# Root of a finished block behind the first key, scatters at the end of a step with two position buffers, and a last pass with own buffers per block

## What was changed

Mixing: the root of the finished block is taken behind the first key instead of the third, and its shift is multiplied inside the first quotient, ahead of the division. The eight scatters of a block stand together at the end of GpSimd's step, with two position buffers and two semaphores. Last pass: eight buffers, all loads issued ahead of all stores, sixteen transfers with the four tokens of a partition in one contiguous piece; the loop is unrolled, the normalizing product goes from VectorE to ScalarE, and a block's sum with the residual follows the statistics of the next block. Since tokens now lie otherwise on the partitions, the shifts from mixing are transposed, stored and loaded anew once, at the start of the expert stage.

```diff
-            def scatter(b, ns):
+            def scatter(b):
                 pool.wait_ge(r_pos, b + 1)
                 pool.sem_inc(r_pool_on)
-                for n in ns:
+                for n in range(2 * TPB):
                     nc.gpsimd.indirect_dma_start(
-                        routed, bass.IndirectOffsetOnAxis(ap=pos_i[:, n:n + 1], axis=0),
-                        xr[b % 2][:, n % TPB, :], None).then_inc(r_sc, 16)
+                        routed, bass.IndirectOffsetOnAxis(ap=pos_i[b % 2][:, n:n + 1], axis=0),
+                        xr[b % 2][:, n % TPB, :], None).then_inc(r_sc[b % 2], 16)
...
-            for i in range(NBLK + 2):
-                if 1 <= i <= NBLK:
+            for i in range(NBLK):
+                if i >= 1:
                     residual_add(i - 1)
+                h2_step(i)
+                mix_r_low(i)
+                squares_low(i)
                 if i >= 2:
-                    scatter(i - 2, range(0, 6))
-                if i < NBLK:
-                    h2_step(i)
-                    mix_r_low(i)
-                if i >= 2:
-                    scatter(i - 2, range(6, 2 * TPB))
-                if i < NBLK:
-                    squares_low(i)
+                    scatter(i - 2)
+            residual_add(NBLK - 1)
+            scatter(NBLK - 2)
+            scatter(NBLK - 1)
...
-                            act.wait_ge(r_sc, (b - 1) * 16 * 2 * TPB)
+                            act.wait_ge(r_sc[b % 2], (b // 2) * 16 * 2 * TPB)
...
-                    if past_one and m == 2:
+                    if past_one and m == 0:
                         xr_root(i - 1)
...
-            def scan_quotient(b, m):
+            def scan_quotient(b, m, before_division=None):
                 num, den = ekn[:, 1 + m, :], ek2[:, m, 1, :]
                 link(stt(den, st_b[:, m, 0:BLK], 1e-8, den, ADD, ADD))
                 dve.wait_ge(c_er, b * DC + m + 1)
                 link(stt(den, e_r[:, m, :], 1.0, den, ADD, MUL))
+                if before_division:
+                    before_division()
                 link(nc.vector.reciprocal(den, den))
...
-                if b >= 1:
-                    dve.wait_ge(r_sc, b * 16 * 2 * TPB)
+                if b >= 2:
+                    dve.wait_ge(r_sc[b % 2], (b // 2) * 16 * 2 * TPB)
...
-                cp(pos_i[:, :], pos_f[:, :]).then_inc(r_pos, 1)
+                cp(pos_i[b % 2][:, :], pos_f[:, :]).then_inc(r_pos, 1)
...
                 if following:
                     scan_sums(i + 1, 0)
-                if past_one:
+                    scan_quotient(i + 1, 0, (lambda: xr_shift(i - 1)) if past_one else None)
+                elif past_one:
                     xr_shift(i - 1)
                 if following:
-                    scan_quotient(i + 1, 0)
                     scan_products(i + 1, 1)
...
-        FS = 4
-        fx = [sb(f"fx{n}", [P, TPB, D], at=shared_from + n * 4 * TPB * D) for n in range(FS)]
-        at = shared_from + FS * 4 * TPB * D
-        fy = [sb(f"fy{n}", [P, TPB, 2 * D], at=at + n * 8 * TPB * D) for n in range(FS)]
-        at += FS * 8 * TPB * D
-        f_ld, f_sum, f_steps, f_v, f_r, f_done = [sem(f"f_loaded{n}") for n in range(FS)], sem("f_summed"), sem("f_steps"), sem("f_variances"), sem("f_roots"), sem("f_done")
-        f_st = [sem(f"f_stored{n}") for n in range(FS)]
-        fbn, fmv = sb("fbn", [P, TPB, 6], at=at), sb("fmv", [P, TPB, 2], at=at + 128)
-        fv, fr, fs = sb("fv", [P, TPB], at=at + 192), sb("fr", [P, TPB], at=at + 256), sb("fs", [P, TPB], at=at + 320)
+        fx = [sb(f"fx{n}", [P, TPB, D], at=shared_from + n * 4 * TPB * D) for n in range(NBLK)]
+        at = shared_from + NBLK * 4 * TPB * D
+        fy = [sb(f"fy{n}", [P, TPB, 2 * D], at=at + n * 8 * TPB * D) for n in range(NBLK)]
+        at += NBLK * 8 * TPB * D
+        f_ld, f_sum, f_steps, f_v, f_r = [sem(f"f_loaded{n}") for n in range(NBLK)], sem("f_summed"), sem("f_steps"), sem("f_variances"), sem("f_roots")
+        f_s, f_on, f_done, f_st = sem("f_shifts"), sem("f_normalized"), sem("f_done"), sem("f_stored")
+        fbn = [sb(f"fbn{n}", [P, TPB, 6], at=at + n * 512) for n in range(2)]
+        fmv = [sb(f"fmv{n}", [P, TPB, 2], at=at + 128 + n * 512) for n in range(2)]
+        fv, fr, fs = ([sb(f"{s}{n}", [P, TPB], at=at + where + n * 512) for n in range(2)]
+                      for s, where in (("fv", 192), ("fr", 256), ("fs", 320)))
+        shift_t, shift_own = sb("shift_t", [N_TOK // P, P]), sb("shift_own", [P, NBLK, TPB])
+        f_sht, f_shc, f_shs, f_shl = sem("f_shift_transposed"), sem("f_shift_copied"), sem("f_shift_stored"), sem("f_shift_loaded")
...
+            sp.wait_ge(f_shc, 1)
+            sp.dma_start(shift_dram, shift_t[:, :]).then_inc(f_shs, 16)
+            sp.wait_ge(f_shs, 16)
+            sp.dma_start(shift_own[:, :, :], shift_dram.rearrange("(b n) m -> b (n m)", b=NBLK).rearrange("b (p t) -> p b t", p=P)).then_inc(f_shl, 16)
...
-            def load_block(b, n):
-                sp.dma_start(fy[n][:, :, :], pairs[:, bass.ds(b * TPB, TPB), :]).then_inc(f_ld[n], 16)
-                sp.dma_start(fx[n][:, :, :], x3_blocks[:, bass.ds(b * TPB, TPB), :]).then_inc(f_ld[n], 16)
-
-            def store_block(b, n):
+            def own_rows(t, b, k=1):
+                return t[b * k * BLK:(b + 1) * k * BLK, :].rearrange("(p t) d -> p (t d)", p=P)
+
+            for b in range(NBLK):
+                sp.dma_start(fy[b][:, :, :].rearrange("p t d -> p (t d)"), own_rows(expert_out, b, 2)).then_inc(f_ld[b], 16)
+                sp.dma_start(fx[b][:, :, :].rearrange("p t d -> p (t d)"), own_rows(x3_dram, b)).then_inc(f_ld[b], 16)
+            for b in range(NBLK):
                 sp.wait_ge(f_done, b + 1)
-                sp.dma_start(out_blocks[:, bass.ds(b * TPB, TPB), :], fx[n][:, :, :]).then_inc(f_st[n], 16)
-
-            for n in range(FS):
-                load_block(n, n)
-            with sp.Fori(1, NBLK // FS) as i:
-                for n in range(FS):
-                    store_block(i * FS - FS + n, n)
-                    sp.wait_ge(f_st[n], i * 16)
-                    load_block(i * FS + n, n)
-            for n in range(FS):
-                store_block(NBLK - FS + n, n)
-            for n in range(FS):
-                sp.wait_ge(f_st[n], 16 * (NBLK // FS))
+                sp.dma_start(own_rows(out, b), fx[b][:, :, :].rearrange("p t d -> p (t d)")).then_inc(f_st, 16)
+            sp.wait_ge(f_shl, 16)
+            sp.wait_ge(f_st, 16 * NBLK)
...
-            with pool.Fori(0, NBLK // FS) as i:
-                for n in range(FS):
-                    pool.wait_ge(f_ld[n], i * 32 + 32)
-                    nc.gpsimd.tensor_tensor(fy[n][:, :, 0:D], fy[n][:, :, 0:D], fy[n][:, :, D:2 * D], ADD).then_inc(f_sum, 1)
+            for b in range(NBLK):
+                pool.wait_ge(f_ld[b], 32)
+                nc.gpsimd.tensor_tensor(fy[b][:, :, 0:D], fy[b][:, :, 0:D], fy[b][:, :, D:2 * D], ADD).then_inc(f_sum, 1)
...
+            nc.tensor.transpose(b_h[0:N_TOK // P, 0:P], shift_x3[:, :], ident[:, :]).then_inc(f_sht, 1)
+            pe.wait_ge(f_shc, 1)
...
+            act.wait_ge(f_sht, 1)
+            fn(shift_t[:, :], b_h[0:N_TOK // P, 0:P], ACT.Copy).then_inc(f_shc, 1)
...
-            def last_pass(i):
-                for n in range(FS):
-                    b = i * FS + n
-                    act.wait_ge(f_v, b + 1)
-                    fn(fr[:, :], fv[:, :], ACT.Sqrt).then_inc(f_r, 1)
-
-            with act.Fori(0, NBLK // FS) as i:
-                last_pass(i)
+            for b in range(NBLK):
+                act.wait_ge(f_v, b + 1)
+                fn(fr[b % 2][:, :], fv[b % 2][:, :], ACT.Sqrt).then_inc(f_r, 1)
+                act.wait_ge(f_s, b + 1)
+                for t in range(TPB):
+                    last = fn(fy[b][:, t, 0:D], fy[b][:, t, 0:D], ACT.Identity, scale=fr[b % 2][:, t:t + 1], bias=fs[b % 2][:, t:t + 1])
+                last.then_inc(f_on, 1)
...
-            def last_pass(i):
-                for n in range(FS):
-                    b = i * FS + n
-                    y = fy[n][:, :, 0:D]
-                    fin_s.start(b)
-                    dve.wait_ge(f_sum, b + 1)
-                    for t in range(TPB):
-                        last = nc.vector.bn_stats(fbn[:, t, :], fy[n][:, t, 0:D])
-                    fin_s.link(last)
-                    dve.sem_inc(e_on)
-                    for t in range(TPB):
-                        last = nc.vector.bn_aggr(fmv[:, t, :], fbn[:, t, :])
-                    fin_s.link(last)
-                    fin_s.link(ts(fv[:, :], fmv[:, :, 1], LN_EPS, None, ADD))
-                    nc.vector.reciprocal(fv[:, :], fv[:, :]).then_inc(f_v, 1)
-                    dve.wait_ge(f_r, b + 1)
-                    fin_s.link(tt(fs[:, :], fmv[:, :, 0], fr[:, :], MUL))
-                    fin_s.link(tt(fs[:, :], fs[:, :], shift_x3[:, bass.ds(b * TPB, TPB)], ADD))
-                    for t in range(TPB):
```

(69 more changed lines are left out.)

## What the kernel has to compute

```python
x = x + ln(gated_scan(ln(x)))     # z = sigmoid(n @ Wg.T), h = (1 - z) h + z c along a sequence of 1024
x = x + ln(ternary_ffn(ln(x)))    # 256 -> 1024 -> 1024 -> 1024 -> 256
x = x + ln(rwkv(ln(x)))           # keys, values, receptance; out = (a + e^(u+k) v) / (b + e^(u+k)), then
                                  # x + sigmoid(xr @ Wr2) * (relu(xk @ Wk2)^2 @ Wv2)
x = x + ln(moe(ln(x)))            # 8 experts, the best 2 of a token by Wg, weights by a softmax of two
```

## The kernel as it stood

| what | us |
|---|---|
| median of 3 runs | 1898.65 |
| the profiled execution: its time | 1891.62 |
| the profiled execution: its span | 1889.8 |
| TensorE busy (83% of the span) | 1559.9 |
| VectorE busy (66%) | 1238.1 |
| ScalarE busy (43%) | 811.4 |
| GpSimd busy (27%) | 505.7 |
| stretch 1000 to 1050 of the span (mixing): TensorE, VectorE, ScalarE, GpSimd busy | 44.70, 40.62, 33.27, 28.72 |

### One profiled run, no edit

The page is one execution under the profiler, slowest core; times in us unless marked ns, Lnnn a source line. Parts: engine busy times, 40 slices in busy tenths (PEclk is TensorE's granted clock), DMA queues, the critical chain, the costliest instruction groups (busy, mean ns, idle before and its releaser), DMA issues. The chain is left out here.

```text
span 1889.8 us, 27397 instructions
## 1 busy us (share of the span) xinstructions
PE 1559.9 (83%) x8340; PEld 1244.6 (66%) x8377; DVE 1238.1 (66%) x3022; ACT 811.4 (43%) x1285; POOL 505.7 (27%) x427
## 2 busy tenths in 40 slices
PE   2598989899999999945998988886509999999930
PEld 1487878787777778844887887776506666666620
DVE  7556665666666666437777988877325666666658
ACT  4444444444444444223675666755403333333310
POOL 0111212121212131213445454555311111111121
PEclk8799999999999999976999999998759999999975
DMA  7110212020303030211001100000048111111146
GB/s 281 37 49 30 80 30 80 13 97 2 107 3 108 2 108 2 96 72 58 1 23 46 40 25 27 35 35 35 34 169 344 49 48 50 48 48 49 38 159 211
DMA packets 73411, 130.73 MB, mean 69 GB/s; under 512 B 7641, under 2 KB 48881, under 8 KB 70945
## 3 DMA queue, kind: packets, MB, share of 16 engines
q1 hardware_dynamic: 65856, 96.29, 15.1%
q0 software_dynamic: 6528, 17.97, 2.6%
q10 hardware_dynamic: 864, 14.16, 1.8%
HBM read 77.77 MB, written 50.61 MB: 68 GB/s over the span
## 5 line engine op out<-in xcount | busy, mean ns | idle before, releaser
L421 PE MATMUL bank<-ha_hi,h1w 128*128 128x512 f32 x512 | 200.7, 392 | 8.3 <-DVE ha_lo L709 7.1
L421 PE MATMUL bank<-hb_lo,h2w 128*128 128x512 f32 x512 | 199.4, 390 | 1.1 <-issue 1.1
L421 PE MATMUL bank<-hb_hi,h2w 128*128 128x512 f32 x512 | 199.8, 390 | 0.0
L421 PE MATMUL bank<-ha_lo,h1w 128*128 128x512 f32 x512 | 199.4, 389 | 0.0
L558 ACT ACTIVATE f<-bank,vecs 128x512 f32<-128x512 f32 x128 | 87.4, 689 | 231.4 <-PE bank L421 223.5
L1783 POOL DMA_INDIRECT expert_rows<-y,dest_i x72 | 69.3, 962 | 363.1 <-ACT y L1911 363.1
L1831 PE MATMUL bank<-m_hi,xT_hi 128*128 x288 | 164.3, 570 | 0.0
L352 POOL TENSOR_SCALAR o<-o,mv,r2a 128x256 f32<-128x256 f32 x32 | 40.7, 1285 | 388.9 <-ACT r2a L526 388.9
L421 PE MATMUL bank<-yt_hi,w 128*128 128x512 f32 x256 | 107.2, 419 | 41.3 <-issue 34.0
L1894 ACT ACTIVATE xT_hi<-bank 128x256 fp32r<-128x256 f32 x72 | 27.6, 384 | 229.1 <-PE bank L1805 229.1
L421 PEld LDWEIGHTS bank<-ha_hi,h1w 128*128 128x128 f32 x512 | 96.1, 188 | 31.0 <-DVE ha_lo L709 9.8
(11 more groups left out here) (396 smaller groups left out, 4555.3 us busy)
## 6 DMA issues: line engine op xcount, KB each, us to landing
piece<-in_m_dram SPq DMA_DIRECT2D x48, 256.0 KB, 2.7
expert_w_hi<-piece_hi SPq DMA_DIRECT2D x48, 256.0 KB, 2.0
rows<-routed_rows SPq DMA_DIRECT2D x72, 130.0 KB, 2.0
m_hi<-expert_w_hi ACTq DMA_DIRECT2D x3, 3072.0 KB, 22.2
fy<-expert_rows SPq DMA_DIRECT2D x8, 1024.0 KB, 6.6
expert_w_lo<-piece_lo SPq DMA_DIRECT2D x48, 128.0 KB, 2.0
m_lo<-expert_w_lo ACTq DMA_DIRECT2D x3, 1536.0 KB, 26.1
xa<-in_x_dram SPq DMA_DIRECT2D x8, 512.0 KB, 5.6
```

Source lines behind the costliest of these rows:

```text
L421: last = mm(dst[:, :], a, y, start=n == 0, stop=n == 2 * n_k - 1)
```

## A guess before measuring

TensorE was taken to set the pace in mixing, and waits for buffers to delay the last pass. From 1898.65 us, 15 us off mixing and 15 off the last pass gave about 1868 us, range 1852 to 1884.

## On the chip

New time over old: 0.9848, so faster.

The changed kernel takes 1870.12 us (median of 4 runs, 1864.67 to 1872.71) where the kernel before took 1898.25 us (4 runs): ratio 0.9848, with a 95% interval of 0.9825 to 0.9872. That is 28.1 us less. The profiled execution took 1864.67 us, its span is 1862.9 us.

A forecast was written before the change was run, and what follows sets the result against it.

The forecast's parts named there:

- Scatters off TensorE's path: Mixing: moving two scatters from ahead of the squared keys' low part saves 2.6 us in each of six steps, about 15 us.
- The root: Mixing: VectorE's 7 us wait per step for the root goes, but counts little because VectorE has slack against TensorE.
- The idea that VectorE's chain is as long as TensorE's: Mixing, rival in the experiments: neither edit alone is worth much; scatters alone gain 0 to 5 us, root alone 2 to 7.
- The way to a slower kernel: Mixing: residual sum 4 us later reaches TensorE in six steps, 24 us; last pass gains nothing; about 1907 us; slower, chance 0.04.
- The last pass: Last pass: without waits for buffers the eighth sum starts 19 us earlier, at about 1856.5 instead of 1875.5; 15 us counted.
- The shifts' detour: Start of the experts: the detour lies beside loads that are long anyway and costs 0.

## Afterwards

### Why the prediction was right, and which of its terms were not

**The forecast was 1868 us, from 15 us in mixing and 15 us in the last pass; 1870.1 us came, with 16.1 us in mixing and 13.4 us in the last pass.** The main cause in mixing is the scatters' place in GpSimd's queue: with that move alone the kernel took 1887.8 us against 1899.7, and mixing 13.1 us less. The last pass, changed alone, took the kernel to 1888.3 us: with a buffer for every block no load waits for a store, and the sum of the eighth block starts 32.7 us behind the first load, where it was 56.2 us before. The mechanisms were the forecast ones, but the sum came within 2.1 us of the measured time in part by luck: in both halves errors of several microseconds nearly cancelled.

**Scatters off TensorE's path (forecast: 2.6 us in each of six steps).** The mechanism was right. In GpSimd's queue two scatters stood ahead of the first low part of the squared keys (what is left of them after rounding), which TensorE waits for; that wait fell from 4.2 to 1.8 us when the scatters were moved. The term was mis-sized in three ways that nearly cancel. A step with the move alone became 2.7 to 3.6 us shorter (58.9 to 55.2 us at best), not 2.6, because the wait had cost clock as well. Five steps gained, not six: of the six waits that the forecast counted, 19.1 us in all, four were of 4.1 to 4.2 us and two of 0.9 and 1.6, and a fifth long one lay behind its window. And the last block gave 3.1 us back, which the forecast had not counted.

The clock first. Stretches of 2 us around the wait, kernel before (length, busy us and count of TensorE, its weight loads, VectorE, ScalarE and GpSimd, granted clock, DMA share, GB/s):

```profile
1086.00:1088.00 2.00, 0.00 (x0) 0.00 (x0) 0.00 (x0) 1.97 (x5) 1.54 (x3) 1.00 0.09 31
1088.00:1090.00 2.00, 0.00 (x1) 0.03 (x1) 0.00 (x0) 1.77 (x5) 1.97 (x3) 1.00 0.29 102
1090.00:1092.00 2.00, 2.00 (x10) 2.00 (x11) 0.00 (x0) 1.97 (x3) 2.00 (x2) 0.55 0.00 0
1092.00:1094.00 2.00, 2.00 (x9) 1.73 (x9) 1.94 (x2) 0.44 (x2) 1.54 (x2) 0.60 0.00 0
1094.00:1096.00 2.00, 2.00 (x17) 1.91 (x16) 1.93 (x3) 1.97 (x5) 0.00 (x0) 1.00 0.00 0
```

The same place in the kernel after:

```profile
1086.00:1088.00 2.00, 0.67 (x5) 0.70 (x6) 1.97 (x3) 1.96 (x4) 1.19 (x1) 1.00 0.00 0
1088.00:1090.00 2.00, 2.00 (x15) 1.77 (x14) 1.97 (x3) 2.00 (x5) 1.17 (x1) 1.00 0.00 0
1090.00:1092.00 2.00, 2.00 (x18) 1.95 (x17) 1.97 (x2) 1.97 (x5) 1.89 (x3) 1.00 0.00 0
```

The matmul that ends the wait, and the first of the product that follows 18 matmuls later, from TensorE's timeline (start, duration, instruction, idle time before), kernel before and then after:

```profile
1090.00 0.39 PE L1081 MATMUL bank<-w_v_hi,k_hi 128*128 128x256 f32 x1 [4.11 <-POOL k_lo L970]
...
1094.41 0.28 PE L1040 MATMUL bank<-w_r_hi,xr_hi 128*128 128x256 f32 x1
```

```profile
1087.33 0.36 PE L1082 MATMUL bank<-w_v_hi,k_hi 128*128 128x256 f32 x1 [1.76 <-POOL k_lo L972]
...
1090.22 0.28 PE L1041 MATMUL bank<-w_r_hi,xr_hi 128*128 128x256 f32 x1
```

Before, TensorE stood still for 4.11 us, and then ran for about 4 us near the lower of its two levels (0.55 and 0.60 of full speed, where 1.2 GHz of 2.4 would be 0.50): the 18 matmuls took 4.4 us. After, it stood still for 1.76 us, stayed at 1.00 (2.4 GHz), and did the same 18 in 2.9 us. The clock cost 1.5 us in this step. All five long waits of the kernel before are followed by such a stretch, in three steps 4.4 us for the 18 matmuls and in two 5.3. With the scatters moved alone none of the six waits of 1.6 to 1.8 us is; in the whole change two of six are, 4.4 us behind a wait of 2.06 us and 4.0 behind one of 1.77, while one of 2.15 us is not, so the length of the wait alone does not decide it. The Trainium skill, page "TensorE: Matmul & The Clock Gate", section "Loop structure matters more than you think", says that a long DMA wait between matmuls lets TensorE go cold, to its lower clock; the five long waits agree, with a wait for another engine in place of a DMA. In the step shown, the 2.4 us of shorter wait and the 1.5 us of clock make 3.9; with the scatters moved alone about 0.4 us each came back as longer waits for VectorE (the chosen experts: 6.3 us over five steps in place of 4.3; the scan's product ahead of a transpose: 2.2 us over five, 0.5 before).

The 3.1 us given back. Behind the last block there is no next block whose work would cover a late residual sum. VectorE's waits there for the residual sum on GpSimd (total us, times, longest), from 1290 before and from 1275 after:

```profile
DVE bnC L1440 <- POOL o L939: 1.2, 2, 0.8
```

```profile
DVE bnC L1443 <- POOL o L941: 5.8, 2, 5.4
```

From the store of the seventh block to that of the eighth it is 46.0 us before, 49.1 us after and with the scatters moved alone, and 46.1 us with the root moved alone: the scatters ahead of the last residual sum cost it.

**The root (forecast: little, since VectorE has slack).** Right. With the root taken earlier VectorE's 7 us wait per step went, and the kernel with this alone took 1898.2 us against 1899.7, a difference that isn't clear of zero; mixing was 3.4 us shorter. What is saved is TensorE's wait for the chosen experts (4.3 to 0.9 us over five steps), not VectorE's 7 us. The idea that VectorE's chain is as long as TensorE's, so that only both edits together would help, fell: alone they gave 13.1 and 3.4 us of mixing, together 16.1.

**The way to a slower kernel (scatters in one run delay the residual sum, and this reaches TensorE).** In steady steps the first half held and the second did not: the sum starts 4.1 us after the gated product begins (1118.85 against 1114.77), where it was 0.8 us before, and VectorE reads it from 1121.95, after its end at 1121.40. While it runs it lengthens one small operation of VectorE by 1.6 us (shown in the last section), but TensorE's waits show no trace of that in these steps. Only in the last block did it cost, as above.

**The last pass (forecast: 15 us; came: 13.4).** Both parts of the estimate were off, in opposite ways. GpSimd's sum of the expert rows of the eighth and last block was put 37.2 us behind the first load, by the old spacing of 4.3 us; it came 32.7 us behind it, with blocks 3.8 us apart (contiguous pieces of 4 and 8 KB now, 1 and 2 KB before; that the pieces make the difference was not tried by itself). From that sum's end to the end of the span the forecast had 12 us, and took 4 us off the gain for VectorE and the stores; it took 22.1, 10 more than the 12. In that time VectorE works off four of the eight blocks, because GpSimd's sums had held it up: it needed up to 7.5 us per block while sums ran, and 3.6 us after. That is the main cause of the long end: with GpSimd's sum of the two expert rows cut to one column, VectorE's operations of 1.9 and 2.3 us fell to 0.2, and the last pass took 44.7 us in place of 57.1. The forecast had named VectorE's work as the limit, but took it to need about the spacing of the loads.

**The shifts' detour (the shifts from mixing transposed, stored and loaded anew; forecast: 0).** Right as far as the traces tell: the expert stage took 433.5 to 435.6 us in three kernels with it and 431.8 to 434.3 in three without.

### What to carry to other kernels

An engine's queue is part of the critical path of whatever stands behind in it: look for the operation that the busiest engine waits for, and move what stands ahead of it and is wanted by nobody soon. Size a removed wait of TensorE with the granted clock of the stretch behind it, and look at the last turn of a pipeline by itself, where the work that covers a move is missing. When GpSimd streams over data, allow for VectorE's small operations beside it to last as long as GpSimd's: here those on two tiles and the addition of a constant did, and the aggregation of statistics did not.

### What was not expected of the hardware

Two of VectorE's operations on 128x4 numbers, 0.16 to 0.19 us alone, took 1.90 and 2.32 us when a GpSimd sum of 2.34 us was running, and ended with it; the aggregation of the statistics (0.38 us at 1827.23, inside the sum from 1827.18) ran beside it at its usual length. It also shows in mixing, one row of VectorE in a steady step of the kernel after:

```profile
1119.62 1.81 DVE L1428 TENSOR_TENSOR msq<-mvB,nc1X 128x4 f32<-128x4 f32 x1
```

It ends at 1121.43, with the residual sum on GpSimd (1118.85 to 1121.40). The Trainium skill, page "SBUF — State Buffer", section "Who interferes with whom", says: "A DVE instruction with two SBUF inputs contends with a GpSimd instruction that reads SBUF" (DVE is VectorE, SBUF the on-chip memory that the tiles lie in). It also says that VectorE's modes that use both of its ports contend, with the engine that issues second blocked for the whole of the other's instruction, and that tensor_scalar can enter such a mode. The trace agrees with the first for the product and the difference of two tiles (1.81 and 2.32 us, each to the end of GpSimd's sum); the one-input tensor_scalar that adds a constant is held up to the sum's end as well (1.90 us), but no run here shows which mode it ran in.

The granted clock fell after every wait of 4.1 to 4.2 us, and after waits of 1.6 to 2.2 us only in two of the twelve cases of the two kernels with the scatters moved, so that taking 2.4 us off a wait was worth about 4 us of TensorE's time in a step.
